# The output bias moves to the first-layer weight loads, and the tile load to the end of the queue's step

## The chip, the cores and the metric

The kernel runs on one core of a Trainium2 chip. The metric is the device time of one launch in microseconds (us), as the median of several runs.

## The reference, cut to what matters

The input `x` is 128 sequences of 750 steps with 32 features. Windows of 16 steps (stride 8) are embedded to `D = 128`, which gives 128 x 92 = 11,776 tokens. Then comes one attention layer, and then a mixture of eight experts in which each token goes to its two best:

```
t = layernorm(h)
gates = softmax(t @ Wr + br); top_vals, top_idx = top_k(gates, 2); top_vals /= top_vals.sum()
for e in range(8):
    y = relu(t @ W1[e] + b1[e]) @ W2[e] + b2[e]       # 128 -> 512 -> 128
    out += combine[:, e:e+1] * y
```

The change touches only the expert part: the loads that feed `relu(t @ W1[e])`, `@ W2[e]` and `+ b2[e]`.

## The kernel before, in words

The kernel has four parts, one after the other: attention (groups of four sequences), projection and routing (chunks of 512 tokens), the experts, and the final sum. Routing writes each token twice into a DRAM scratch tensor, `sorted_scratch`, ordered by expert. The expert part then takes it in tiles of 512 rows. There are `TILES = 53` of them, numbered n = 0 to 52 here. Each tile belongs to one expert; a table in SBUF gives the expert (`whosei`) and the first row (`wherei`) of each.

Five engines walk over the tiles, each with its own program, and meet at semaphores. Every engine's function `tile(n, i, q)` is its step for tile n. The helper `tiles` writes out steps 0 to 3 and 48 to 53, and puts 4 to 47 in a loop of four steps a turn; there `n = 4 * i + q`.

**SyncE (SP)** only issues DMAs, in strict order. Step n of before issues, in this order:
- `load_tile(n + 2)`: 260 KB of rows from DRAM to `tin`, a ring of four slots (L472 to L474). It reads the row number into a register, and then waits on `y_out`, so that the results of tile n - 2, which used the same slot, have been written out.
- `load_w2(n + 1)`: 512 KB of second-layer weights, from SBUF to the working copy `w2t` (L463 to L465). It reads the expert number into a register and waits on `part_done` for tile n - 1. Behind it goes the bias `b2t`, a column of 128 numbers (L468), in a ring of two slots, with a wait on `yT_kept`.
- `load_w1(n + 2)`: the first-layer weights, two DMAs of 256 KB each (`w_h` and `w_l`, L455 to L458), after a wait on `hid_done` until the first layer of tile n is done.

**TensorE (PE)** does in step n: first layer F(n,0); second layer S(n-1,2); F(n,1); S(n-1,3); F(n,2); the transposes T(n+1) of the next tile's rows, which need `tin` (L1498); S(n,0); F(n,3); the transposes of the result of tile n - 1 (L1523); S(n,1). Each F or S is three matmuls of 512 columns, recorded on L306, L307 and L308 of the helper `three`. S(n,0) is the first instruction that waits for `w2_in`, which in the kernel before counts the weights and the bias together. F(n,0) waits for `w1_in`.

**ScalarE (ACT)** copies and rectifies (`keep_hid`, L900), splits the transposed rows (`keep_x`, L895) and adds the bias (`keep_yT`, L905). **VectorE (DVE)** makes the low halves (L1205, L1201) and weighs the result (`weigh_y`, `ytok`, L1214). **GpSimd (POOL)** scatters each result tile to DRAM in four indirect DMAs (L690), whose end is counted in `y_out`.

So there are two rings of slots that tie SP to the rest: SP may not load tile n + 2 before tile n - 2 has been scattered, and may not load the first-layer weights of tile n + 2 before F(n,3).

Of the kernel before, what the change touches and what calls it, by code (L numbers as in the profile page):

```python
# [6 lines left out]
ACT = mybir.ActivationFunctionType  # L7
# [9 lines left out]
D = 128  # L17
# [33 lines left out]
TILES = 2 * T // TT + NE - 1  # L51
# [7 lines left out]
XRING = 4  # L59
# [5 lines left out]
def at_least(eng, sem, value):  # L65

    if isinstance(value, int) and value <= 0:
        return
    eng.wait_ge(sem, value)
# [14 lines left out]
def build(nc, x, tok_w, tok_b, wq, wk, wv, wlt, wr, br, w1, b1, w2, b2, out):  # L84
# [8 lines left out]
    with ExitStack() as ctx, nc.allow_non_contiguous_dma("biases once"):  # L93
        def sb(name, shape, dt=F32, stack=ctx):
            return stack.enter_context(nc.sbuf_tensor(name, shape, dt))

        def sem(name):
            return ctx.enter_context(nc.semaphore(name))
# [16 lines left out]
        b2T = sb("b2T", [D, NE])  # L115
# [102 lines left out]
        third = ExitStack()  # L218
        tin = sb("tin", [P, XRING, TR, ROWW], stack=third)
        w1t = sb("w1t", [D, 2, 2, FF], F32R, stack=third)  # L220
        w2t = sb("w2t", [P, 2, WB], F32R, stack=third)
        b2t = sb("b2t", [D, 2], stack=third)
        x_h = sb("x_h", [D, 2, TT], F32R, stack=third)
        x_l = sb("x_l", [D, 2, TT], F32R, stack=third)
        hid_h = sb("hid_h", [P, FC, TT], F32R, stack=third)
# [1 line left out]
        yT = sb("yT", [D, 2, TT], stack=third)  # L227
# [16 lines left out]
        xt_ps, hid_ps, y_ps, yt_ps = bank[0], bank[1:5], bank[5:7], bank[7]  # L244
# [40 lines left out]
        w1_in, w2_in = ([sem(f"{n}{i}") for i in (0, 1)] for n in ("w1_in", "w2_in"))  # L285
        xt_done, xh_kept, xl_kept = (sem(n) for n in ("xt_done", "xh_kept", "xl_kept"))
        hid_done, hidh_kept, hidl_kept, part_done = (sem(n) for n in ("hid_done", "hidh_kept", "hidl_kept", "part_done"))
        yT_kept, yt_done, ytok_kept = (sem(n) for n in ("yT_kept", "yt_done", "ytok_kept"))
# [15 lines left out]
        def three(dst, wh, wl, vh, vl, start, stop):  # L304

            mm(dst, wh, vh, start=start, stop=False)  # L306
            mm(dst, wh, vl, start=False, stop=False)  # L307
            return mm(dst, wl, vh, start=False, stop=stop)  # L308
# [47 lines left out]
        def is_tile(n):  # L356
            return not isinstance(n, int) or 0 <= n < TILES
# [28 lines left out]
        def _(sp):  # L386
# [66 lines left out]
            def load_w1(n, q):  # L453

                e = sp.value_load(whosei[0:1, bass.ds(n, 1)], min_val=0, max_val=NE - 1)  # L455
                at_least(sp, hid_done, FC * (n - 1))
                for half, src in ((0, w1_h), (1, w1_l)):
                    sp.dma_start(w1t[:, q % 2, half].bitcast(F32),  # L458
                                 src[:, bass.ds(e * FF, FF)].bitcast(F32)).then_inc(w1_in[q % 2], 16)

            def load_w2(n, q):

                e = sp.value_load(whosei[0:1, bass.ds(n, 1)], min_val=0, max_val=NE - 1)  # L463
                at_least(sp, part_done, FC * (n - 1))
                sp.dma_start(w2t[:, q % 2].bitcast(F32), w2s[:].rearrange("p e n -> p (e n)")[:, bass.ds(e * WB, WB)].bitcast(F32)  # L465
                             ).then_inc(w2_in[q % 2], 16)
                at_least(sp, yT_kept, n - 1)
                sp.dma_start(b2t[:, q % 2:q % 2 + 1], b2T[:, bass.ds(e, 1)]).then_inc(w2_in[q % 2], 16)  # L468

            def load_tile(n, i, q):  # L470

                row = sp.value_load(wherei[0:1, bass.ds(n, 1)], min_val=0, max_val=SORTED_ROWS - TT)  # L472
                at_least(sp, y_out[q % 2], 16 * TR * (2 * i + q // 2 - 1))
                sp.dma_start(tin[:, q], sorted_dram[bass.ds(row, TT), :].rearrange("(p r) w -> p r w", p=P)  # L474
                             ).then_inc(tile_in[q], 16)
# [7 lines left out]
            for n in (0, 1):  # L483
                load_w1(n, n)
                load_w2(n, n)
# [5 lines left out]
            load_tile(1, 0, 1)  # L491

            def tile(n, i, q):
                if not isinstance(n, int) or n + 2 < TILES:
                    load_tile(n + 2, i + (q + 2) // XRING, (q + 2) % XRING)
                if not isinstance(n, int) or 2 <= n + 1 < TILES:
                    load_w2(n + 1, q + 1)
                if not isinstance(n, int) or n + 2 < TILES:
                    load_w1(n + 2, q)

            tiles(sp, tile)
            for half in (0, 1):
                sp.wait_ge(y_out[half], 16 * TR * ((TILES + 1 - half) // 2))
# [200 lines left out]
        def _(act):  # L704
            A = nc.scalar.activation
# [186 lines left out]
            def keep_x(n, q):  # L892
                at_least(act, xt_done, n + 1)
                at_least(act, hid_done, FC * (n - 1))
                A(x_h[:, q % 2], xt_ps[:], ACT.Copy).then_inc(xh_kept, 1)  # L895

            def keep_hid(n, f):
                at_least(act, hid_done, FC * n + f + 1)
                at_least(act, part_done, FC * (n - 1) + f + 1)
                A(hid_h[:, f], hid_ps[f][:], ACT.Relu).then_inc(hidh_kept, 1)  # L900

            def keep_yT(m, b):
                at_least(act, part_done, FC * (m + 1))
                at_least(act, yt_done, m - 1)
                A(yT[:, b], y_ps[b][:], ACT.Identity, bias=b2t[:, b:b + 1]).then_inc(yT_kept, 1)  # L905

            keep_x(0, 0)

            def tile(n, i, q):
                if is_tile(n):  # L910
                    keep_hid(n, 0)
                    keep_hid(n, 1)
                if is_tile(n - 1):
                    keep_yT(n - 1, (q - 1) % 2)
                if is_tile(n):
                    keep_hid(n, 2)
                if is_tile(n + 1):
                    keep_x(n + 1, q + 1)
                if is_tile(n):
                    keep_hid(n, 3)  # L920

            tiles(act, tile)


# [318 lines left out]
        def _(pe):  # L1243
# [257 lines left out]
            def first_layer(n, i, q, f):  # L1501
                b = q % 2
                if f == 0:
                    at_least(pe, xl_kept, n + 1)
                    at_least(pe, w1_in[b], 32 * (2 * i + q // 2 + 1))
                at_least(pe, hidl_kept, FC * (n - 1) + f + 1)
                high, low = (w1t[:, b, half, f * P:(f + 1) * P] for half in (0, 1))
                three(hid_ps[f][:], high, low, x_h[:, b], x_l[:, b], True, True).then_inc(hid_done, 1)

            def second_layer(n, i, q, f):  # L1510
                b = q % 2
                if f == 0:
                    at_least(pe, yT_kept, n - 1)
                    at_least(pe, w2_in[b], 32 * (2 * i + q // 2 + 1))
                at_least(pe, hidl_kept, FC * n + f + 1)
                high, low = (w2t[:, b, (2 * f + half) * D:(2 * f + half + 1) * D] for half in (0, 1))
                three(y_ps[b][:], high, low, hid_h[:, f], hid_l[:, f], f == 0, f == FC - 1).then_inc(part_done, 1)
# [10 lines left out]
            def tile(n, i, q):  # L1528
                now, past_i, past_q = is_tile(n), i if q else i - 1, (q - 1) % XRING
                if now:  # L1530
                    first_layer(n, i, q, 0)
                if is_tile(n - 1):
                    second_layer(n - 1, past_i, past_q, 2)
                if now:
                    first_layer(n, i, q, 1)
                if is_tile(n - 1):
                    second_layer(n - 1, past_i, past_q, 3)
                if now:
                    first_layer(n, i, q, 2)
                if is_tile(n + 1):  # L1540
                    turn_tile(n + 1, i, q + 1)
                if now:
                    second_layer(n, i, q, 0)
                    first_layer(n, i, q, 3)
                if is_tile(n - 1):
                    turn_y(n - 1, past_q % 2)
                if now:
                    second_layer(n, i, q, 1)
# [24 lines left out]
```

## Time and profile before

| | us |
|---|---|
| median of 3 runs | 1755.44 (1749.8 to 1756.28) |
| the profiled execution | 1753.14 |
| its span | 1751.3 |
| PE busy over the span | 1543.9 (88%) |
| DVE, ACT, POOL busy | 1171.7, 1034.1, 766.3 |
| expert part, S(0,0) to S(51,0) | 1270.98 to 1671.31 |

All times of instructions are counted from the start of the span. The profiled execution took 1.8 us more than its span, which is the time around it. PE is the busiest engine, but the share is a mean over four parts; the expert part has to be read by itself.

### The profile page before, as it was taken

Reading aid. Unit: us, or ns where it says so; the run is one execution under the profiler, and the core shown is the slowest. Engines: PE = TensorE matmul, PEld = TensorE weight load, DVE = VectorE, ACT = ScalarE, POOL = GpSimd, SP = SyncE. Lnnn points to the kernel's source line nnn. Section 1 sums busy time; section 2 is a strip of 40 time slices with the busy share of each in tenths; the row PEclk is TensorE's granted clock in tenths of the full one; section 3 lists DMA queues with packets and bytes.
Section 4 is the critical chain, followed back from the end, with each engine's and each line's share of the span. In section 5 each row is a group of like instructions: output and inputs, shape, how many; then the busy total and the mean of one; then the engine's idle time right before and its main releaser. Section 6 shows DMA issues by size and latency. Waiting matters only on the chain.

```text
span 1751.3 us, 34080 instructions
## 1 busy us (share of the span) xinstructions
PE 1543.9 (88%) x8684; PEld 1243.6 (71%) x8684; DVE 1171.7 (67%) x2860; ACT 1034.1 (59%) x2207; POOL 766.3 (44%) x884
## 2 busy tenths in 40 slices
PE   6779999999999999999989999999498888888830
PEld 4558878878878878887867788888376666666630
DVE  3558887887887887887856677777354555455532
ACT  2457777877877777877856555555144444444410
POOL 1453332332333333333346766666534454445455
PEclk8889999999999999999989999999699999999975
DMA  2312222122222222222256555564445566556658
GB/s 73 114 49 85 75 91 78 68 95 76 71 90 78 81 79 78 82 77 78 100 195 230 198 201 205 210 218 165 151 158 204 192 212 201 187 201 207 203 180 314
DMA packets 126439, 247.32 MB, mean 141 GB/s; under 512 B 23856, under 2 KB 75200, under 8 KB 123456
## 3 DMA queue, kind: packets, MB, share of 16 engines
q1 hardware_dynamic: 103952, 204.37, 33.4%
q0 software_dynamic: 15008, 34.34, 5.9%
q10 hardware_dynamic: 7440, 8.15, 1.3%
q8 instruction: 17, 0.28, 0.1%
q14 instruction: 22, 0.18, 0.0%
HBM read 100.78 MB, written 90.43 MB: 109 GB/s over the span
## 4 chain that ended last, share of the span: by engine, by line
PE 42%; issue 20%; POOL 19%; DMA 8%; DVE 6%; ACT 2%; SPq 2%; POOLq 1%; DVEq 0%; ACTq 0%
POOL sorted_scratch L663 9%; PE bank L306 9%; PE bank L308 8%; PE bank L307 8%; PE bank L1330 6%; PE bank L1260 4%; PE bank L1358 3%; DMA b2t<-b2T 3%; DMA y_scratch<-ytok,tin 3%; POOL y_scratch L690 3%; POOL rstdA L563 2%; PE bank L1251 1%; DVE total L1005 1%; PE bank L1282 1%; DVE probT_l L1028 1%
## 5 line engine op out<-in xcount | busy, mean ns | idle before, releaser
L556 POOL TENSOR_TENSOR prob<-expo,inv 92x368 f32<-92x368 f32 x256 | 204.9, 801 | 519.0 <-DVE inv L1015 519.0
L690 POOL DMA_INDIRECT y_scratch<-ytok,tin x212 | 202.9, 957 | 231.9 <-DVE ytok L1214 157.7
L1205 DVE SCALAR_TENSOR_TENSOR hid_l<-bank,hid_h 128x512 fp32r<-128x512 f32 x212 | 146.6, 692 | 203.4 <-ACT hid_h L900 197.8
L900 ACT ACTIVATE hid_h<-bank 128x512 fp32r<-128x512 f32 x212 | 126.7, 598 | 217.0 <-PE bank L308 216.4
L663 POOL DMA_INDIRECT sorted_scratch<-trow,posi x184 | 179.8, 977 | 57.0 <-issue 56.1
L1330 PE MATMUL bank<-z,xnT 128*92 128x368 f32 x512 | 202.0, 476 | 0.0
L838 ACT ACTIVATE aT_h<-bank 128x512 fp32r<-128x512 f32 x184 | 110.1, 598 | 127.2 <-PE bank L1392 127.1
L1039 DVE TENSOR_TENSOR w2s<-bank,w2s 128x368 fp32r<-128x368 f32 x256 | 136.7, 534 | 69.2 <-ACT w2s L793 69.2
L1010 DVE TENSOR_REDUCE peak<-bank 92x4 f32<-92x368 f32 x256 | 136.0, 531 | 68.8 <-PE bank L1330 66.1
L784 ACT ACTIVATE expo<-cent 92x368 f32<-92x368 f32 x256 | 130.0, 508 | 73.7 <-DVE cent L1020 65.9
L1058 DVE TENSOR_TENSOR aT_l<-bank,aT_h 128x512 fp32r<-128x512 f32 x184 | 123.7, 689 | 62.6 <-ACT aT_h L838 54.7
L1028 DVE TENSOR_TENSOR probT_l<-bank,probT_h 92x368 fp32r<-92x368 f32 x256 | 134.8, 527 | 22.6 <-ACT probT_h L770 22.6
L749 ACT ACTIVATE z<-bank 128x368 f32<-128x368 f32 x256 | 122.0, 477 | 35.1 <-PE bank L308 32.6
L1020 DVE TENSOR_TENSOR cent<-bank,peak 92x368 f32<-92x368 f32 x256 | 137.4, 537 | 1.1
L1005 DVE TENSOR_REDUCE total<-expo 92x4 f32<-92x368 f32 x256 | 133.8, 522 | 5.8 <-ACT expo L784 5.7
L306 PE MATMUL bank<-hid_h,w2t 128*128 128x512 f32 x212 | 94.4, 446 | 46.0 <-DMA b2t<-b2T 39.5
L793 ACT ACTIVATE w2s<-bank 128x368 fp32r<-128x368 f32 x256 | 121.5, 475 | 18.0 <-PE bank L308 15.2
L815 ACT ACTIVATE val<-bank 128x368 f32<-128x368 f32 x256 | 119.7, 468 | 20.9 <-PE bank L308 20.8
L1358 PE MATMUL bank<-ident,prob 92*92 92x92 f32 x1024 | 124.5, 245 | 5.9 <-POOL prob L556 5.9
L770 ACT ACTIVATE probT_h<-bank 92x368 fp32r<-92x368 f32 x256 | 119.3, 466 | 0.3
L306 PE MATMUL bank<-probT_h,xtok_h 92*128 92x368 f32 x256 | 111.6, 436 | 6.8 <-DVE w2s L1039 6.1
L1358 PEld LDWEIGHTS bank<-ident,prob 92*92 92x92 f32 x1024 | 103.8, 126 | 16.7 <-POOL prob L556 6.8
(190 smaller groups left out, 3993.8 us busy)
## 6 DMA issues: line engine op xcount, KB each, us to landing
ax_scratch<-val SPq DMA_DIRECT2D x64, 736.0 KB, 3.7
arow<-ax_scratch SPq DMA_DIRECT2D x23, 2048.0 KB
w2t<-w2s SPq DMA_DIRECT2D x53, 512.0 KB
tin<-sorted_scratch SPq DMA_DIRECT2D x53, 260.0 KB
w1t<-w_h SPq DMA_DIRECT2D x53, 256.0 KB
w1t<-w_l SPq DMA_DIRECT2D x53, 256.0 KB
xin<-in_x_dram SPq DMA_DIRECT2D x32, 372.0 KB
yin<-y_scratch SPq DMA_DIRECT2D x46, 256.0 KB, 4.6
```

The source lines that it names most:

```text
L306: mm(dst, wh, vh, start=start, stop=False)
L307: mm(dst, wh, vl, start=False, stop=False)
L308: return mm(dst, wl, vh, start=False, stop=stop)
L556: nc.gpsimd.tensor_tensor(prob[:, k % 2], expo[:, k % 2], inv[:, k % 2].unsqueeze(2).to_broadcast([S, HH, S]), ALU.mult).then_inc(prob_kep ...
L663: pool.indirect_dma_start(out=sorted_dram, out_offset=bass.IndirectOffsetOnAxis(ap=posi[:, q, choice, r:r + 1], axis=0), in_=trow[:, q, ch ...
L690: pool.indirect_dma_start(out=y_dram, out_offset=bass.IndirectOffsetOnAxis(ap=tin[:, b, r, D:D + 1].bitcast(I32), axis=0), in_=ytok[:, b % ...
L1005: V.tensor_reduce(total[:, ks % 2], expo[:, ks % 2], AX_X, ALU.add).then_inc(total_kept, 1)
L1020: V.tensor_tensor(cent[:, k % 2], sc, peak[:, k % 2].unsqueeze(2).to_broadcast([S, HH, S]), ALU.subtract).then_inc(cent_kept, 1)
L1028: V.tensor_tensor(probT_l[:, kt % 2], probT_ps[kt % 2][0:S, 0:GT].rearrange("j (h i) -> j h i", h=HH), probT_h[:, kt % 2].bitcast(F32), AL ...
L1205: V.scalar_tensor_tensor(hid_l[:, f], hid_ps[f][:], 0.0, hid_h[:, f].bitcast(F32), ALU.max, ALU.subtract).then_inc(hidl_kept, 1)
L1330: mm(score_ps[k % 2][0:S, 0:GT], xnT[:, q, b * S:(b + 1) * S], z[:, q, b, half * HH:(half + 1) * HH, :], start=True, stop=True).then_inc(s ...
L1358: ins = nc.tensor.transpose(probT_ps[kt % 2][0:S, m * S:(m + 1) * S], prob[:, kt % 2, m], ident[0:S, 0:S])
```

## The change

The bias becomes a ring of four slots (`XRING`), and its DMA moves from behind the second-layer weights of tile n + 1 to behind the first-layer weights of tile n + 2. Its semaphore moves with it: F(n,0) now waits for three DMAs (48) and S(n,0) for one (16). Within a step of SP, `load_tile(n + 2)` moves from the front to the end. A step of SP is then: w2 (n + 1), w1 high and low (n + 2), bias (n + 2), rows (n + 2). Before it was: rows (n + 2), w2 (n + 1), bias (n + 1), w1 high and low (n + 2). The bias's wait on `yT_kept` is now for tile n - 2. The number of DMAs and their sizes are the same.

```
-        b2t = sb("b2t", [D, 2], stack=third)
+        b2t = sb("b2t", [D, XRING], stack=third)
...
                     sp.dma_start(w1t[:, q % 2, half].bitcast(F32),
                                  src[:, bass.ds(e * FF, FF)].bitcast(F32)).then_inc(w1_in[q % 2], 16)
+                at_least(sp, yT_kept, n - XRING + 1)
+                sp.dma_start(b2t[:, q % XRING:q % XRING + 1], b2T[:, bass.ds(e, 1)]).then_inc(w1_in[q % 2], 16)
...
-                at_least(sp, yT_kept, n - 1)
-                sp.dma_start(b2t[:, q % 2:q % 2 + 1], b2T[:, bass.ds(e, 1)]).then_inc(w2_in[q % 2], 16)
...
             def tile(n, i, q):
-                if not isinstance(n, int) or n + 2 < TILES:
-                    load_tile(n + 2, i + (q + 2) // XRING, (q + 2) % XRING)
                 if not isinstance(n, int) or 2 <= n + 1 < TILES:
                     load_w2(n + 1, q + 1)
                 if not isinstance(n, int) or n + 2 < TILES:
-                    load_w1(n + 2, q)
+                    load_w1(n + 2, q + 2)
+                    load_tile(n + 2, i + (q + 2) // XRING, (q + 2) % XRING)
...
-                A(yT[:, b], y_ps[b][:], ACT.Identity, bias=b2t[:, b:b + 1]).then_inc(yT_kept, 1)
+                A(yT[:, b % 2], y_ps[b % 2][:], ACT.Identity, bias=b2t[:, b:b + 1]).then_inc(yT_kept, 1)
...
-                    keep_yT(n - 1, (q - 1) % 2)
+                    keep_yT(n - 1, (q - 1) % XRING)
...
-                    at_least(pe, w1_in[b], 32 * (2 * i + q // 2 + 1))
+                    at_least(pe, w1_in[b], 48 * (2 * i + q // 2 + 1))
...
-                    at_least(pe, w2_in[b], 32 * (2 * i + q // 2 + 1))
+                    at_least(pe, w2_in[b], 16 * (2 * i + q // 2 + 1))
```

## Rows read from the trace of the kernel before

**Rows 1.** PE's waits, 1283 to 1672 us: waiting line, releaser, total, times, longest.

```profile
PE bank L306 <- DMA b2t<-b2T: 39.5, 39, 1.7
...
PE bank L1498 <- DMA tin<-sorted_scratch: 3.2, 5, 1.6
```

**Rows 2.** PE's timeline: start, duration, instruction; in brackets the idle time before and its releaser.

```profile
1270.98 0.78 PE L306 MATMUL bank<-hid_h,w2t 128*128 128x512 f32 x1
...
1272.78 0.40 PE L308 MATMUL bank<-x_h,w1t 128*128 128x512 f32 x1
...
1277.57 0.48 PE L306 MATMUL bank<-hid_h,w2t 128*128 128x512 f32 x1
...
1405.17 0.49 PE L306 MATMUL bank<-hid_h,w2t 128*128 128x512 f32 x1 [1.46 <-DMA b2t<-b2T]
...
1406.42 0.39 PE L308 MATMUL bank<-x_h,w1t 128*128 128x512 f32 x1
...
1412.38 0.49 PE L306 MATMUL bank<-hid_h,w2t 128*128 128x512 f32 x1 [0.51 <-DMA b2t<-b2T]
...
1418.55 0.33 PE L1498 MATMUL bank<-ident,tin 128*128 128x128 f32 x1
...
1420.64 0.49 PE L306 MATMUL bank<-hid_h,w2t 128*128 128x512 f32 x1 [1.43 <-DMA b2t<-b2T]
...
1671.31 0.47 PE L306 MATMUL bank<-hid_h,w2t 128*128 128x512 f32 x1 [1.23 <-issue]
```

**Rows 3.** The chain that ended last, pieces from 1277 to 1424 us: start, duration, what.

```profile
1277.37 0.44 PE bank L1498 x4
...
1405.22 2.53 DMA y_scratch<-ytok,tin
...
1409.62 2.45 DMA b2t<-b2T
...
1415.30 0.69 DVE ytok L1214
...
1420.58 2.54 DMA y_scratch<-ytok,tin
```

**Rows 4.** SP's DMA issues, timeline: start, time to issue, DMA.

```profile
1273.31 0.50 SPq L458 DMA_DIRECT2D w1t<-w_h  x1
...
1404.56 0.54 SPq L458 DMA_DIRECT2D w1t<-w_l  x1
...
1407.92 0.35 SPq L474 DMA_DIRECT2D tin<-sorted_scratch  x1
1408.98 0.51 SPq L465 DMA_DIRECT2D w2t<-w2s  x1
1409.62 0.51 SPq L468 DMA_DIRECT2D b2t<-b2T  x1
1411.49 0.48 SPq L458 DMA_DIRECT2D w1t<-w_h  x1
1412.09 0.54 SPq L458 DMA_DIRECT2D w1t<-w_l  x1
1415.75 0.34 SPq L474 DMA_DIRECT2D tin<-sorted_scratch  x1
```

**Rows 5.** SP's register loads by line: duration min/median/max ns, first and last start.

```profile
L455 SPq TENSOR_LOAD <-whosei x53: 267/852/929, 1250.4 to 1668.9; - x53
L463 SPq TENSOR_LOAD <-whosei x53: 263/268/542, 1252.8 to 1671.2; - x53
L472 SPq TENSOR_LOAD <-wherei x53: 267/541/634, 1260.0 to 1663.6; - x53
```

**Rows 6.** Busy time by stretch: PE, PEld, DVE, ACT, POOL (x instructions), clock, DMA share, GB/s.

```profile
1380.00:1410.00 30.00, 25.91 (x125) 20.31 (x124) 15.51 (x24) 13.42 (x23) 14.60 (x16) 1.00 0.60 198
...
1407.50:1408.00 0.50, 0.50 (x3) 0.39 (x3) 0.50 (x1) 0.00 (x0) 0.00 (x0) 1.00 0.00 0
...
1408.50:1409.00 0.50, 0.50 (x4) 0.41 (x3) 0.27 (x1) 0.32 (x1) 0.00 (x0) 1.00 0.17 37
```

## The prediction

> **What bounds the kernel now.** I read the shares on the page first and set them aside: PE at 88% is a mean over four parts. The change touches only the experts, so I took PE's waits in that stretch [rows 1]. One wait stands out: the second layer waits 39.5 us in 39 steps for the bias `b2t`, the small DMA issued behind the second-layer weights. The tile rows `tin` cost PE only 3.2 us. From this alone one would say that taking the bias off that path is worth some 40 us. That is what has to be tested against what comes next in line.
>
> PE's timeline gives the rhythm [rows 2]. S(17,0) starts at 1405.17, S(18,0) at 1412.38 and S(19,0) at 1420.64: two tiles take 15.47 us, 7.735 a tile. Over the 51 steps from S(0,0) at 1270.98 to S(51,0) at 1671.31 it is 400.3 us. 51 x 7.735 is 394.5, so 5.8 us are irregular: a few disturbed steps, less what the first ones save (6.59 us from S(0,0) to S(1,0)). PE is busy 25.91 of 30 us in a steady stretch [rows 6], so its work is 0.864 x 7.735 = 6.7 us a tile; some 1 us a tile is wait.
>
> The chain says who makes it wait [rows 3]. A result tile's scatter lands (1405.22 + 2.53 = 1407.75); that lets SP issue `tin` (1407.92), then `w2t` (1408.98), then the bias (1409.62) [rows 4]; the bias lands 2.45 us after its issue began and frees S(18,0). So `w2t` and the bias are late only because they stand in SP's queue behind the tile load, which waits for a scatter. S(18,0) leads by way of `ytok` (1415.30) to the scatter that ends at 1423.12: a circle over two tiles.
>
> **Part 1: the bias and `w2t` leave that path.** In the new step w2(n + 1) comes first. It then waits only for S(n-1,3), more than a full tile before S(n+1,0) needs it, and the old path from release to landing was 1412.38 - 1407.75 = 4.6 us. The bias of tile n + 2 is issued behind its first-layer weights and needed only by F(n+2,0), which follows S(n+1,0), most of a step later; its slot came free with tile n - 2. So the wait of rows 1 goes: a gain of up to 39.5 us, as far as nothing else is late. The ring of four, the other counts (48 and 16) and the slot numbers in `keep_yT` change no duration: 53 bias DMAs before and after, the same ScalarE instruction.
>
> **Part 2: the tile load moves behind the first-layer weights.** Here the price lies. `load_w1(n + 2)` waits for F(n,3), and that runs after S(n,0). Before, only the weights waited there. Now bias and tile load are queued behind this wait, and T(n+2), which needs those rows, stands directly before S(n+1,0), one tile later. That closes a new circle over a single tile, from S(n,0) to S(n+1,0):
> - S(n,0) begins, F(n,3) ends: 1406.42 + 0.39 - 1405.17 = 1.64 [rows 2].
> - F ends, SP issues w1 high: F(0,3) ends at 1272.78 + 0.40 = 1273.18, the DMA starts at 1273.31, the one time in rows 2 and 4 where SP does wait for it: 0.13.
> - w1 high start to w1 low start 0.60 (1411.49 to 1412.09), w1 low 0.54 [rows 4].
> - gap 0.13 and bias 0.51: as behind `w2t` (1409.49 to 1409.62) [rows 4]. The issue of 0.5 KB takes as long as that of 512 KB.
> - bias end to tile start: 1410.13 to 1411.49 = 1.36, taken from the next DMA that stood behind a bias. Of this 0.85 is the register load.
> - tile issue to T: 1415.75 to 1418.55 = 2.80 [rows 2, 4].
> - T to S: 0.44 [rows 3].
>
> Sum: 1.64 + 0.13 + 0.60 + 0.54 + 0.13 + 0.51 + 1.36 + 2.80 + 0.44 = 8.15 us a tile. That is above both PE's 6.7 and the old 7.735. The stall before S goes, and a stall of about 1.5 us before T comes, in every step instead of a long and a short one by turns.
>
> **The unknown term** is the register load of the row number (L472), which SP must finish before it can issue the tile. Its price depends on what stands before it [rows 5]: median 0.27 us behind the tile's DMA (L463), 0.54 behind the two w1 DMAs (L472), 0.85 behind `w2t` and the bias (L455). Behind w1 high, w1 low and bias there is no row. I take 0.85, since the nearest row also has the bias last. Bounds: 0.27, and one more such step, about 1.2. Before, this load was covered by the wait for the scatter; now nothing covers it. The Trainium skill ("DMA: Bandwidth & Descriptors", Latency and other measured facts) gives such a load a floor of about 600 ns. The trace goes under that, to 0.27, and over it. By 0.6 the circle would be 7.90 and the kernel about 7 us slower.
>
> **Does the scatter still bind?** S(17,0) to the tile issue that its scatter released is 1415.75 - 1405.17 = 10.58 us. In the new order that tile's issue comes one step after that S plus the first six terms (4.91 us), at 8.15 + 4.91 = 13.1. The scatter is done 2.5 us before; it would bind only under a step of 5.7 us, less than PE's own work.
>
> **Do the bytes collide?** The tile's issue starts 0.54 + 0.13 + 0.51 + 1.36 = 2.54 us after w1 low's. The w1 low issued at 1404.56 was through by 1407.50, 2.94 later, where the DMA share falls to 0.00; the tile issued at 1407.92 began to move in the slice from 1408.50 [rows 4, 6], about 0.9 later. So 2.54 + 0.9 = 3.4 against 2.94: free, with half a us to spare.
>
> The Trainium skill's rule that a DMA be issued early and waited for late ("DMA: Bandwidth & Descriptors", Rules for kernel authors) speaks against this edit, whose w2 half obeys it and whose tile half breaks it. By it alone one could not say which wins; the sum above does.
>
> **The sum.** 51 steps x 8.15 = 415.7. For irregular steps I add 4 (estimate: between 0 and the old net 5.8 and more, since PE now has 1.5 us of slack in each step to absorb some, and the cheap first steps are lost). 419.7 against 400.3 is +19.4. Before S(0,0) and after S(51,0) nothing changes. The profiled 1753.14 becomes 1772.5; the median of the runs was 2.3 higher, so 1775.
>
> **The rivals.**
> - *The register load costs 0.54 or so* (it depends on time since big DMAs, and a tiny bias adds nothing). For it: L472 has cost that up to now. 7.84 x 51 + 4 = 403.8, +3.5: 1759, no change. Chance 0.18.
> - *The load is short, faster.* If the 0.51 us of the bias's issue gives it time to recover, it costs 0.27. 7.57 x 51 + 4 = 390.1, -10.2: 1745. It decides below 0.30. Against it: L455 is dearest right behind a bias. 0.05.
> - *Relief*: SP gets the tile load out early enough, the circle over the scatter binds: (10.58 + 2.80 + 0.44) / 2 = 6.91 a tile, 51 x 6.91 + 4 = 356, -44: 1711. For it: rows 1. Against it: two w1 issues and a bias after F(n,3) take 1.9 us alone. 0.03.
> - *Collision*: the tile's 260 KB queue behind the 512 KB. Up to 1 us a step (estimate: half the time those bytes moved), +50 more: about 1825; in small doses 1790 to 1800. 0.08.
> - *The clock*: more regular stalls, and PE falls from 2.4 to 1.2 GHz. In the steady stretch it stood at 1.00 with 14% idle [rows 6]; 18% is not far from it. The 1.64 and 0.44 would double: +2.1 a step, over 1860. 0.03.
>
> The forecast, with the load between 0.75 and 1.2 us, has 0.63; its high end is 8.50 x 51 + 4 = 437.5, +37: 1793. The range takes in the second case and the high end with a few us of irregular steps: 1753 to 1799. Outside are the two fast cases and most of collision and clock.
>
> Within 0.5% (8.8 us, about what a measurement of this kernel can tell) is the first rival: 0.18. Faster 0.08, slower 0.74.
>
> **What would show it.** Right: PE's waits no longer name `b2t`; about 50 waits of L1498 on `tin`, near 1.5 us each; the steps even, near 8.15; SP's order w2, w1, w1, bias, tin with 1.3 to 1.4 us between bias and tin; no wait of L474 on the scatter; L472's register load at 0.85. Wrong: steps under 7.7, a tile issue that starts less than 1.5 us after w1 low's ended, or waits of S(n,0) that stay.

## The result and the profile after

The changed kernel takes 1762.94 us (median of 10 runs, 1758.9 to 1765.98) against 1754.45 for the kernel before in the same runs: ratio 1.0052, 95% interval 1.004 to 1.0065. It is slower by 8.5 us. The direction and the mechanism were as forecast; the size was not, since 20 us had been forecast (1775 us). The profiled execution has a span of 1761.2 us against 1751.3.

PE's and SP's waits in the expert part, 1283 to 1682 us (waiting line, releaser, total, times, longest):

```profile
PE bank L1497 <- DMA tin<-sorted_scratch: 66.7, 50, 2.0
```

```profile
SPq L458 <- PE bank L308: 128.8, 49, 2.9
SPq L474 <- DMA y_scratch<-ytok,tin: 0.4, 1, 0.4
```

PE's waits for the bias [rows 1] are gone, all 39.5 us of them. In their place T (L1497 here) waits 50 times for the tile, 66.7 us in all. SP waits for a matmul ahead of the first-layer weights in nearly every step, and only once for a scatter. So the wait was not removed; it moved to another DMA and grew.

PE's timeline over one step, the rows that answer to [rows 2]; then the last S of the 51 steps:

```profile
1271.89 0.78 PE L306 MATMUL bank<-hid_h,w2t 128*128 128x512 f32 x1
...
1409.31 0.48 PE L306 MATMUL bank<-hid_h,w2t 128*128 128x512 f32 x1
...
1410.56 0.39 PE L308 MATMUL bank<-x_h,w1t 128*128 128x512 f32 x1
...
1416.91 0.66 PE L1497 MATMUL bank<-ident,tin 128*128 128x128 f32 x4 [1.33 <-DMA tin<-sorted_scratch]
1417.33 0.48 PE L306 MATMUL bank<-hid_h,w2t 128*128 128x512 f32 x1
...
1681.40 0.48 PE L306 MATMUL bank<-hid_h,w2t 128*128 128x512 f32 x1
```

SP's issues in the same step, and its register loads by line (L472 reads the tile's row number):

```profile
1411.07 0.49 SPq L458 DMA_DIRECT2D w1t<-w_h  x1
1411.68 0.52 SPq L458 DMA_DIRECT2D w1t<-w_l  x1
1412.34 0.52 SPq L461 DMA_DIRECT2D b2t<-b2T  x1
1413.96 0.34 SPq L474 DMA_DIRECT2D tin<-sorted_scratch  x1
```

```profile
L472 SPq TENSOR_LOAD <-wherei x53: 265/542/635, 1260.9 to 1677.0; - x53
```

The step can be followed from row to row. S(n,0) begins at 1409.31, F(n,3) ends at 1410.95. SP issues the weights, the bias and, 4.65 us after S began, the tile. T starts 2.95 us later, and the next S at 1417.33: 8.02 us. Over the 51 steps it is 1681.40 - 1271.89 = 409.5 us, 8.03 a step, against 400.3 and 7.85. That is 9.2 of the 9.9 us by which the span grew. Of the rest, the first S begins 0.9 us later and what follows the last one is 0.2 us shorter; the first S moved about from 1268.6 to 1273.4 in the experiments below, so nothing is read into it.

Term by term, in us. The step shown is one of 51, and they range from 7.84 to 8.69, so the last column has the mean of each term over all of them:

| term of the circle | forecast | step shown | mean of 51 |
|---|---|---|---|
| S(n,0) begins, F(n,3) ends | 1.64 | 1.64 | 1.65 |
| to w1 high; w1 high to low; w1 low | 0.13; 0.60; 0.54 | 0.12; 0.61; 0.52 | 0.13; 0.62; 0.53 |
| gap and bias | 0.64 | 0.66 | 0.68 |
| bias end to tile issue | 1.36 | 1.10 | 1.13 |
| tile issue to T | 2.80 | 2.95 | 2.88 |
| T to S | 0.44 | 0.42 | 0.41 |
| sum | 8.15 | 8.02 | 8.03 |

### The profile page after: what moved, and what is told of

Read it like the earlier page. It is cut to its first block, busy times and chain, and to the rows that moved or that the text cites. A ratio compares the mean times of both kernels' runs of the same rounds, so it can differ in the third digit from the quotient of the medians.

```text
span 1761.2 us, 34091 instructions
## 1 busy us (share of the span) xinstructions
PE 1536.7 (87%) x8684; PEld 1237.8 (70%) x8684; DVE 1175.5 (67%) x2860; ACT 1038.7 (59%) x2207; POOL 766.9 (44%) x884
## 3 DMA queue, kind: packets, MB, share of 16 engines
q10 hardware_dynamic: 7440, 8.15, 1.3%
## 4 chain that ended last, share of the span: by engine, by line
PE 41%; issue 17%; POOL 16%; DMA 10%; SPq 7%; DVE 5%; ACT 1%; POOLq 0%; DVEq 0%; ACTq 0%
POOL sorted_scratch L662 9%; DMA tin<-sorted_scratch 8%; PE bank L306 8%; PE bank L308 7%; PE bank L307 7%; PE bank L1329 6%; PE bank L1259 4%; PE bank L1357 3%; SPq L458 3%; SPq L472 2%; PE bank L1497 2%; SPq L461 2%; POOL rstdA L562 2%; PE bank L1250 1%; DVE total L1004 1%
## 5 line engine op out<-in xcount | busy, mean ns | idle before, releaser
L1391 PE MATMUL bank<-ident,arow 128*128 128x128 f32 x736 | 114.6, 281 | 2.3 <-DMA hch<-h_scratch 1.7
```

## The experiments

All are compared with the kernel before on the same chip (medians 1749.85 to 1753.83). "Step" is the time from S(0,0) to S(51,0) over 51, in the one profiled execution of each.

| kernel | us | ratio to before (95%) | step |
|---|---|---|---|
| before | 1754.45 | | 7.85 |
| changed | 1762.94 | 1.0052 (1.004 to 1.0065) | 8.03 |
| bias moved alone | 1748.33 | 0.9964 (0.9944 to 0.9985) | 7.70 |
| tile load moved alone | 1724.99 | 0.9838 (0.9796 to 0.9879) | 7.26 |
| tile load between w2 and w1 | 1722.21 | 0.9811 (0.9776 to 0.9846) | 7.16 |
| changed, row number early | 1716.89 | 0.9783 (0.9745 to 0.9821) | 7.13 |
| changed, a second bias DMA | 1784.15 | 1.018 (1.0151 to 1.021) | 8.48 |
| changed, bias ahead | 1724.73 | 0.9846 (0.9816 to 0.9876) | 7.23 |
| changed, bias and row number ahead | 1711.42 | 0.9763 (0.973 to 0.9796) | 7.01 |
| tile load alone, row number early | 1710.26 | 0.9764 (0.9735 to 0.9793) | 7.00 |

**The bias moved alone.** The tile load stays at the front of SP's step (lines against the changed kernel).

```
             def tile(n, i, q):
+                if not isinstance(n, int) or n + 2 < TILES:
+                    load_tile(n + 2, i + (q + 2) // XRING, (q + 2) % XRING)
                 ... load_w2(n + 1, q + 1)
                 ... load_w1(n + 2, q + 2)      # weights, then bias
-                    load_tile(n + 2, i + (q + 2) // XRING, (q + 2) % XRING)
```

> Only the bias moves (ring of four, behind the first-layer weights); the tile load stays at the front of SP's step. Theory (the tile load behind the wait for F(n,3) is what made the change slower): the waits for tin stay small, and the second layer now waits for w2t, issued 0.64 us before the bias was. If w2t's own landing is as late as the bias's was, nothing moves: 1750 to 1757 us. Rival (only the bias was late, w2t had long landed): the two-tile circle shortens by 0.64 us, 25 times: about 1738 us, and no wait of S(n,0) over 1 us.

PE's waits, 1283 to 1660 us:

```profile
PE bank L306 <- DMA w2t<-w2s: 24.8, 27, 1.3
PE bank L1498 <- DMA tin<-sorted_scratch: 7.2, 12, 2.3
```

S(n,0) now waits for `w2t` where it waited for the bias; 24.8 us of 39.5 are still there. The step falls by 0.15 us, the time by 0.4%. So the bias was only the last of two late DMAs, both behind the tile load, and the time is just under the 1750 to 1757 us of that case. Moving the bias is not what made the change slower.

**The tile load moved alone.** The bias stays behind `w2t` in a ring of two (lines against the kernel before).

```
             def tile(n, i, q):
-                ... load_tile(n + 2, i + (q + 2) // XRING, (q + 2) % XRING)
                 ... load_w2(n + 1, q + 1)      # weights, then bias, as before
                 ... load_w1(n + 2, q)
+                ... load_tile(n + 2, i + (q + 2) // XRING, (q + 2) % XRING)
```

> Only the tile load moves to the end of SP's step; the bias stays behind w2t in its ring of two. Theory (one circle over one tile, in which each microsecond between F(n,3) and the tile's issue counts 51 times): the bias's issue and its gap (0.66 us) are out of the circle, 8.02 becomes 7.36 us a step, 51 x 7.36 = 375 against 400 before: about 1730 us; waits for b2t gone, T waits about 0.7 us. Rival (the tile's bytes come too close behind the 512 KB of first-layer weights): the tile stands 0.66 us closer to them, its landing grows from 2.95 us by as much, steps stay near 8.0, about 1763 us.

Two successive T and S in its timeline:

```profile
1411.24 0.66 PE L1497 MATMUL bank<-ident,tin 128*128 128x128 f32 x4 [0.50 <-DMA tin<-sorted_scratch]
1411.65 0.47 PE L306 MATMUL bank<-hid_h,w2t 128*128 128x512 f32 x1
...
1418.30 0.66 PE L1497 MATMUL bank<-ident,tin 128*128 128x128 f32 x4 [0.38 <-DMA tin<-sorted_scratch]
1418.71 0.48 PE L306 MATMUL bank<-hid_h,w2t 128*128 128x512 f32 x1
```

1724.99 us: the half of the change that I called harmful is, without the other half, a gain of 1.6%. The step is 7.26 on the mean (7.06 in the one shown), where 7.36 was expected. The 0.66 us of the bias are gone, and the tile also lands sooner: its pieces in the chain between 1400 and 1460 us last 2.59 to 2.78 us (mean 2.68), against 2.70 to 2.97 (mean 2.85) in the changed kernel. Over all steps the time from its issue to T is 2.72 against 2.88. The rival (bytes too close behind the weights) is excluded: the tile stands closer to them and lands earlier. What makes the change slow is the pair: the tile load behind the wait, and the bias between the two.

**The tile load between w2 and w1.** Not behind the wait for F(n,3) at all.

```
-                    load_w1(n + 2, q + 2)
                     load_tile(n + 2, i + (q + 2) // XRING, (q + 2) % XRING)
+                    load_w1(n + 2, q + 2)
```

> As the changed kernel, but the tile load stands between w2t and the first-layer weights, so it is not behind the wait for F(n,3). Theory: the circle over the scatter is the next bound, (10.58 + 2.80 + 0.44) / 2 = 6.91 us a step, 51 x 6.91 = 352 against 400: 1707 to 1715 us, SP waits for the scatter again, T waits a few tenths. Rival 1: the first-layer weights, now issued later, make F(n,0) wait; steps 7.2 to 7.5. Rival 2 (PE's clock and irregular steps took what the change gained): no better than 1750 us.

PE's and SP's waits, 1283 to 1630 us:

```profile
PE bank L1497 <- DMA tin<-sorted_scratch: 25.2, 33, 1.2
PE bank L306 <- DMA b2t<-b2T: 1.1, 1, 1.1
```

```profile
SPq L474 <- DMA y_scratch<-ytok,tin: 84.7, 47, 3.7
```

SP waits for the scatter again, in 47 steps, and F(n,0) does not wait for its weights. The circle over the scatter is thus the next bound, but at 7.16 us a step rather than 6.91, and the kernel at 1722 rather than 1707 to 1715 us. A part of that quarter of a us stands in its chain: there the scatter takes 2.23 to 4.31 us to land (24 pieces, mean 2.82), against the 2.53 of [rows 3]. In a circle over two tiles that is some 0.15 us a step. The rest, and why the scatters land later, stays open.

**The row number read early.** SP loads it before the wait for F(n,3).

```
+                    row = tile_row(n + 2)           # the value_load of load_tile
                     load_w1(n + 2, q + 2)
-                    load_tile(n + 2, i + (q + 2) // XRING, (q + 2) % XRING)
+                    load_tile(n + 2, i + (q + 2) // XRING, (q + 2) % XRING, row)
```

> As the changed kernel, but SP reads the row number of the tile into its register before it waits for F(n,3). Theory: the register load with its address arithmetic (0.85 us of the 1.10 between bias and tile) leaves the circle, 8.02 becomes about 7.17 us a step, minus 43 us against the changed kernel: about 1719 us, if the tile's landing stays at 2.95 us. Rival (the tile then runs into the bytes of the first-layer weights or of the bias): the landing grows by part of the 0.85 us; steps between 7.2 and 8.0, 1725 to 1760 us. A third: the register load just moves its cost, steps unchanged.

1716.89 us, 36.9 under its kernel before, where the changed kernel was 8.5 over: 45 us by moving one register load. The step falls by 0.90. Of this 0.54 is the load itself and some 0.27 the register arithmetic that stands with it (from bias end to tile issue the mean goes from 1.13 to 0.32); the rest is a sooner landing (2.79 us from issue to T, for 2.88). The register loads (L471 the row number, L455 the expert number right behind it, with no DMA issued between the two):

```profile
L455 SPq TENSOR_LOAD <-whosei x53: 266/870/912, 1247.9 to 1624.5; - x53
...
L471 SPq TENSOR_LOAD <-wherei x53: 263/270/572, 1257.6 to 1623.9; - x53
```

The cost didn't vanish: the row number now loads in 0.27 us, just after the issue of `w2t`, and the expert number behind it takes 0.87. It moved to where SP waits for F(n,3) anyway.

**A second bias DMA.** It doubles the suspected cost and changes nothing else; it writes spare columns that nobody reads, and F(n,0) counts it with the other three DMAs.

```
                 sp.dma_start(b2t[:, q % XRING:q % XRING + 1], b2T[:, bass.ds(e, 1)]).then_inc(w1_in[q % 2], 16)
+                sp.dma_start(b2t[:, XRING + q % XRING:XRING + q % XRING + 1], b2T[:, bass.ds(e, 1)]).then_inc(w1_in[q % 2], 16)
```

> As the changed kernel, with a second copy of the bias DMA right behind the first (into four spare columns that nobody reads). Theory (each microsecond between F(n,3) and the tile's issue counts 51 times): the step grows by the 0.66 us of the issue and its gap, 8.02 to 8.68 us, plus 33 us against the changed kernel, about 1796 us. The register load behind it tells two readings apart: if its length comes from bytes in flight, it starts where the weights' bytes have just passed and falls to 0.3 to 0.5 us (about 1785 us); if it comes from the number of DMAs issued before it, it rises to 0.85 us (about 1810 us). Rival (the landing, not the issue, sets the step, as in a queue of bytes): the later issue finds free DMA engines and the landing shrinks; below 1775 us.

Its register loads of the row number, and the stretches around one of them, which started at 1415.0 (PE, PEld, DVE, ACT, POOL, clock, DMA share, GB/s):

```profile
L473 SPq TENSOR_LOAD <-wherei x53: 263/271/544, 1262.5 to 1702.1; - x53
```

```profile
1414.25:1414.75 0.50, 0.50 (x4) 0.41 (x3) 0.07 (x1) 0.50 (x1) 0.00 (x0) 1.00 1.03 381
1414.75:1415.00 0.25, 0.25 (x3) 0.21 (x2) 0.22 (x1) 0.00 (x0) 0.00 (x0) 1.00 0.86 272
1415.00:1415.50 0.50, 0.50 (x4) 0.41 (x3) 0.47 (x1) 0.00 (x0) 0.37 (x1) 1.00 0.09 1
```

For comparison, a quarter of a us within such a load of 0.55 us in the changed kernel (it starts at 1413.0), and within L455's load of 0.87 us in the kernel before (it starts at 1410.2):

```profile
1413.00:1413.25 0.25, 0.25 (x3) 0.20 (x2) 0.00 (x0) 0.25 (x1) 0.00 (x0) 1.00 1.03 377
```

```profile
1410.50:1410.75 0.25, 0.25 (x3) 0.21 (x2) 0.04 (x1) 0.18 (x1) 0.03 (x1) 1.00 1.10 426
```

1784.15 us, 33.6 over its kernel before, so 25 more than the changed kernel's 8.5. The DMA adds some 0.66 us to each step and the register load gives 0.27 back (0.54 to 0.27): it now starts as the DMA share falls from 0.86 to 0.09, when the weights' bytes have passed. 0.39 x 51 is 20; the rest are a few longer steps. In the profiled execution, the slowest of its four (1787.8 us), the clock granted to TensorE was below 1.00 in ten stretches of 10 us between 1300 and 1610 us, and the longest steps of its trace, 9.11 to 9.62 us, lie at or beside them. That is the reading by bytes in flight (about 1785 us), not by the number of DMAs (1810), nor by the landing (below 1775).

**The bias ahead of the wait.** It stays a DMA of its own, issued before SP waits for F(n,3); the ring of four allows it.

```
                 e = sp.value_load(whosei[0:1, bass.ds(n, 1)], min_val=0, max_val=NE - 1)
+                if isinstance(n, int) and n == 2:
+                    sp.wait_ge(hid_done, 1)
+                ... wait and DMA of the bias, moved here
                 at_least(sp, hid_done, FC * (n - 1))
                 ... w1 high, w1 low
-                ... wait and DMA of the bias
```

> As the changed kernel, with the bias DMA issued ahead of the wait for F(n,3) instead of behind the weights (in step 2 its issue first waits for the first F, so that its semaphore can't run ahead). Theory: the 0.66 us leave the circle, as with the tile load moved alone: 7.2 to 7.4 us a step, 1722 to 1730 us. Rival (it is the bias's 128 tiny writes ahead of the tile that stretch its landing from 2.80 to 2.95 us): the landing falls back too, another 0.15 us a step, 1716 us.

1724.73 us, as with the tile load moved alone (1724.99). The 0.66 us leave the circle, and the landing falls too, to 2.58 to 2.77 us (mean 2.68, in the chain from 1400 to 1460 us). Together that is 8.02 - 0.66 - 0.17 = 7.19, against 7.23 measured; the 1716 us of the rival were priced too low. The bias is not shown to be the cause of the longer landing: in the same stretch of the chain the kernel with the row number early has a bias right ahead of the tile and a mean of 2.72, and the one with two biases ahead of it 2.84, no more than the changed kernel.

**Bias and row number ahead of the wait**, the two edits together:

> As the changed kernel, with bias and row number both ahead of the wait for F(n,3): only the two weight DMAs stand between F(n,3) and the tile. Theory: the circle over SP falls under PE's own work, and the one over the scatter binds, as in the kernel that moves the tile load alone with its row read early (1710 us, steps of 6.5 and 7.2 by turns): 1708 to 1713 us, SP waiting for the scatter in most steps. Rival (the tile's bytes now collide with those of the weights): landing over 3.3 us, 1717 us or more.

**The tile load moved alone, row number early**: the second kernel with the fourth's edit, no ring of four.

> The kernel before, with the tile load moved to the end of SP's step and its row number read ahead of the wait for F(n,3); the bias stays behind w2t, ring of two. Theory: as the kernel above with bias and row number ahead, 1708 to 1716 us, which would say that the ring of four is not needed for the gain. Rival (the bias's wait for yT of tile n - 1, now on SP's way, comes late): 5 to 10 us slower than that.

1711.42 and 1710.26 us, both as expected and the same within their intervals. The waits of the second, PE and then SP, 1283 to 1622 us:

```profile
PE bank L1501 <- DMA tin<-sorted_scratch: 17.2, 26, 2.3
```

```profile
SPq L465 <- PE bank L308: 29.3, 43, 1.2
SPq L477 <- DMA y_scratch<-ytok,tin: 14.8, 40, 2.4
SPq L458 <- PE bank L308: 2.5, 6, 0.7
SPq L468 <- ACT yT L908: 1.8, 10, 0.2
```

SP now waits for the scatter in 40 steps and for F(n,3) (L458) in only 6; the 43 waits of L465 hold up `w2t`, which is needed only a step later. Its chain passes over every second scatter:

```profile
1404.90 2.24 DMA y_scratch<-ytok,tin
...
1407.31 2.78 DMA tin<-sorted_scratch
...
1418.82 2.25 DMA y_scratch<-ytok,tin
```

That is 13.92 us for two tiles, 6.96 a tile, close to the 6.91 expected of the circle over the scatter. The bound has passed to that circle; with the disturbed steps the mean is 7.0. The bias's wait for ScalarE (L468) costs 1.8 us over the whole part, so the ring of four buys nothing here. These two are the fastest versions, both 2.4% faster than before.

## Why the prediction was right or wrong

**Part 1, the bias and `w2t` leave the path: right.** The 39.5 us of waits went.

**Part 2, the new circle over one tile: right as a mechanism.** It was named with its terms, and in the step shown six of the eight came out within 0.02 us. (The 0.44 from T to S was the length of a T in the chain, not the distance of their starts; that it fits is luck.) Waits moved to L1498's `tin` (50 of them, of 1.33 us on average), the steps became even, SP no longer waits for the scatter. Experiments from both sides confirm it: one DMA more on the circle cost 25 us, the same DMA taken off it gave 34, the register load taken off it gave 45 (each as the difference to its own kernel before, against +8.5).

**The size was wrong, and the step that failed is the register load.** I had written: "I take 0.85, since the nearest row also has the bias last." It took 0.54, which is 0.31 x 51 = 15.8 us less. The rule behind the choice, that the length depends on which DMA stands before, was wrong. The second bias DMA and the early row number show what it goes with here: 0.27 us while few or no bytes move, 0.54 behind the two w1 DMAs, 0.85 to 0.87 with the 512 KB of `w2t` in flight. Right behind the issue of `w2t`, before its bytes move, the load takes 0.27 us. Behind w1 high, w1 low and bias it is the weights' 256 KB transfers that move, so the row to take was L472's own, 0.54 [rows 5]. I had held this as a rival at 0.18.

That 1762.94 us lies within the stated range, 1753 to 1799, owes something to luck: the low end was there for that rival. The forecast's own case, a load of 0.75 us or more, begins at 8.05 x 51 + 4 = 414.6, which is 1770 us.

Two smaller errors went the other way or added to it:
- In the step shown the rest of the gap between bias and tile was 0.05 us longer than taken, and the landing 0.15 us longer (2.95 for 2.80). Over all 51 steps it is 0.08 for each (0.59 for 0.51, and 2.88 for 2.80; the time from issue to T ranges from 2.74 to 3.02): +8 us. Why the landing grew was not settled: it is shorter in both kernels that take the bias from before the tile, but also in one that leaves it there.
- For irregular steps I had added 4 us; against 51 steps like the one shown there were 0.5 (409.5 - 51 x 8.02). With the circle's terms (-0.13 x 51 = -6.6) this makes up the difference between +19.4 and +9.2.

**Where the irregular steps went.** The kernel before had 5.8 us of them net. One cause is shown in both traces: GpSimd's scatter pauses for 2.24 us at the same tile.

Before, GpSimd's pause and the following T of PE:

```profile
1505.59 0.95 POOL L690 DMA_INDIRECT y_scratch<-ytok,tin  x1 [2.24 <-issue]
...
1513.20 0.66 PE L1498 MATMUL bank<-ident,tin 128*128 128x128 f32 x4 [1.62 <-DMA tin<-sorted_scratch]
1515.32 0.79 PE L306 MATMUL bank<-hid_h,w2t 128*128 128x512 f32 x1 [1.46 <-DMA b2t<-b2T]
```

After:

```profile
1512.90 0.96 POOL L689 DMA_INDIRECT y_scratch<-ytok,tin  x1 [2.24 <-issue]
...
1521.26 0.66 PE L1497 MATMUL bank<-ident,tin 128*128 128x128 f32 x4 [1.73 <-DMA tin<-sorted_scratch]
```

Before, where the scatter set the pace, this step took 10.02 us, 2.3 over the mean. After, the tile's issue came 8.02 + 4.65 = 12.7 us after S, the scatter's release some 10.6 [rows 2, 4], so the scatter had 2 us in hand, and the step took 8.41, 0.4 over. In the faster kernels that step is long again (8.97, 9.03 and 9.12 in three of them). A second cause is the clock, and in this place it comes right behind the first. PE stood idle for 1.62 us before T and 1.46 before S, and then ran at half clock (0.50, the level of 1.2 GHz): the third matmul of an F, 0.39 us long at 1406.42, took 0.63 at 1517.61. So the next step took 9.25 us. Together the two steps took 19.27 us, the two before them 15.53.

```profile
1515.00:1520.00 5.00, 4.68 (x13) 3.81 (x14) 1.31 (x3) 0.60 (x1) 0.00 (x0) 0.50 0.81 275
```

Before, the clock was granted at less than 1.00 in three places of this part; after, in none of the same stretches, though PE waits there in every step:

```profile
1290.00:1320.00 30.00, 26.09 (x118) 20.20 (x117) 14.52 (x23) 12.93 (x22) 14.04 (x15) 0.94 0.60 206
1350.00:1380.00 30.00, 27.36 (x123) 21.72 (x124) 14.18 (x22) 12.85 (x22) 12.63 (x14) 0.94 0.58 193
1500.00:1530.00 30.00, 26.32 (x113) 20.71 (x112) 13.96 (x21) 12.19 (x21) 12.43 (x13) 0.89 0.52 173
```

```profile
1290.00:1320.00 30.00, 24.44 (x116) 18.87 (x114) 14.91 (x23) 13.90 (x23) 13.49 (x15) 1.00 0.58 189
1350.00:1380.00 30.00, 24.68 (x121) 19.19 (x120) 14.88 (x23) 13.99 (x23) 14.68 (x16) 1.00 0.59 193
1500.00:1530.00 30.00, 24.44 (x117) 18.97 (x117) 15.14 (x23) 13.71 (x23) 14.49 (x16) 1.00 0.60 201
```

How much of the 5.8 us is the one and how much the other stays open. That even steps with a wait in each hold the clock up is not borne out: the kernel with the second bias DMA has them too, and its profiled execution was granted less than 1.00 in ten stretches.

**The rivals.** "The register load costs 0.54 or so" was right about the load, and its 1759 us came closer than the forecast's 1775; but with the longer gap and landing the step was 8.03, not 7.84. The 8.5 us lie just inside the 8.8 that the prediction counted as no change; still, with ten runs of each kernel the interval, 1.004 to 1.0065, stands clear of 1: slower by 0.5%. "Relief" did not come here, as argued. It came in the kernels in which SP's part of the circle was shortened: a step of 7.0 against its 6.91. Neither collision with the weights' bytes (the DMA share had fallen to 0.02 from 1413.75 to 1414.00, where the tile's issue starts) nor a lower clock was seen in the changed kernel. "A step of 5.7 us" as the point at which the scatter binds stands only for the changed kernel's queue: each us taken off SP's part moves it up.

## What to carry to other kernels

In a queue that issues in order, place each load by the wait ahead of it: what stands behind a wait inherits it, with the issue time of all between. Moving the tile load behind the weights gained 1.6% by itself and moving the bias 0.4%; together they lost 0.5%, because the second put 0.66 us of issue on the circle that the first had made the bound, and the tile landed some 0.16 us later. What doesn't depend on the wait (register loads, small DMAs) belongs ahead of it: moving the register load alone turned the loss into a gain of 2.2%.

## What the runs showed of the hardware

- The time of SyncE's register load from SBUF went with the traffic of the moment: 0.27 us with few or no bytes moving (DMA share 0.09 from 1415.00 to 1415.50 with the second bias DMA), 0.54 while the 256 KB weight transfers moved (share 1.03 from 1413.00 to 1413.25), 0.85 to 0.87 while the 512 KB of `w2t` moved. Neither the number of DMAs issued before it nor which one was last explains it: right behind the issue of `w2t` it took 0.27. The share does not tell 0.54 from 0.87 (1.03 and 1.10); whether the size of a transfer's rows does was not tried.
- A DMA of 0.5 KB took 0.52 us to issue, as much as one of 256 KB.
- GpSimd's indirect scatters paused now and then with nothing in the trace that they waited for: 2.24 us at the same tile in the two traces. The 2 us that the scatter had in hand in the changed kernel hid most of it: the step took 8.41 us there, 10.02 before.
